# A decoder of two layers on one core: the prologue rebuilt

## The diff under test

- The large weight load has a semaphore of its own; the last four loads of x come right behind it and ahead of the bias rows, the rotary table and the output matrices of the state space block. Each consumer waits for the load that it needs.
- The two roots of a batch's norm lie side by side in one tile, and one power makes both.
- The two copies of the decay rows, formerly together ahead of the first step that was not among the first four loads' moments, are at two places: ahead of batch 6's moments, and ahead of batch 2's normalisation. The gain of the weights goes with the second.
- The sums that centre the weights move on TensorE from ahead of all batches to ahead of batch 2's T3, and their copies on ScalarE from ahead of all batches to T4.
- The first gate product moves on VectorE from T5 to T3.
- All engines have new orders, most different at the start.

```diff
     "POOL": (
-        "204315762164w0500w374172560001x332111224003313210022x111000332252117633322yy543344554z454777666556447775554446"
+        "013267546470w2305w1714605003032x1112122006331134200227x0110033221141335y223332y54455z6445477766556447775554446"
...
     "DVE": (
-        "203451027361461075435627w02640ww2074013050x006a0117500a21131011100b0011003000000b0020000002wx2002221c111221111"
+        "012306327154507642314567w010306ww70467020x0002a51145001a331110110020b01100000000b0020002w20000x012221c11226111"
...
-            sp.dma_start(W[:, early_w:W_N], w_in[:, early_w:W_N]).then_inc(weights_loaded, 16)
+            sp.dma_start(W[:, early_w:W_N], w_in[:, early_w:W_N]).then_inc(projections_loaded, 16)
+            for b in range(SLOTS, B):
+                load_x(b)
             sp.dma_start(rows[:, :], rows_in[early_r:R_N].partition_broadcast(128)).then_inc(weights_loaded, 16)
             sp.dma_start(rope[:, :], rope_in).then_inc(weights_loaded, 16)
             sp.dma_start(wc[:, :, :], wc_in.rearrange("p (b d) -> p b d", b=B)).then_inc(weights_loaded, 16)
-            for b in range(SLOTS, B):
-                load_x(b)
...
-                    if inner:
-                        ins = pool.tensor_tensor(rstd2[s.b][:, :], veps2[s.b][:, :], minus_half[:, :], ALU.pow)
-                        if s.L == "m":
-                            mark(ins)
-                    if s.L != "s1":
-                        ins = pool.tensor_tensor(rstd[s.b][:, :], veps[s.b][:, :], minus_half[:, :], ALU.pow)
-                    ins.then_inc(rstd_ready, 1)
+                    root, of = (both_rstd, both_veps) if s.L == "m" else (rstd2, veps2) if inner else (rstd, veps)
+                    exponent = minus_half[:, :, :] if s.L == "m" else minus_half[:, 0, :]
+                    pool.tensor_tensor(root[s.b], of[s.b], exponent, ALU.pow).then_inc(rstd_ready, 1)
...
-            rows_stored = False
             for s in order["DVE"]:
...
-                if not rows_stored and ((s.kind, s.q) != ("T1", 0) or s.b >= SLOTS):
-                    store_rows()
-                    rows_stored = True
+                if (s.kind, s.b, s.q) == ("T1", B - 2, 0):
+                    store_row(0)
+                if (s.kind, s.b, s.q) == ("T1", 2, 1):
+                    store_row(1)
+                    gain()
...
                                       dt[:, 2:3], None, ALU.mult).then_inc(misc_drained[m], 1)
+                    mark(dve.scalar_tensor_tensor(m_y2[s.b], m_zt[s.b], 1.0, m_zs[s.b], ALU.add, ALU.mult))
                 if s.kind == "T5":
-                    mark(dve.scalar_tensor_tensor(m_y2[s.b], m_zt[s.b], 1.0, m_zs[s.b], ALU.add, ALU.mult))
...
                 if s.kind == "T4":
+                    centre_weights()
                     m = free(s)
...
                 if s.kind == "T3":
+                    if s.b == 2:
+                        sum_weights()
```

More of the change, by code:

```diff
@@ L167 @@
     "PE": (
[L168 to L180, removed]
+        "++03+201210324651+435764756w7001036ww76+40027+++++0x0+002531a00451+aa1aa++aa1a+110+0100b01++1a+++bb00++++00bb0"
@@ new lines @@
+        "0002000200awb00b+a2a0axab000aaa122aa121c1aa1cc22aaaa1a1aa11+ba1a1cc11a1110ccb110310b1b0bb110bc301bbab1b00bb200"
+        "2aa23a2033200d0a3bba2b2badad3b2b2bc2b0b32dbd02122dd1221d00c++0013c0ccc3013c10cc00002c3c221a21122312211bbccabb1"
+        "01c033cbbccbaabaa0c00aa03cc3a0c0c3ada33caa323331aa2d3a13a2daaa31d3d3d13aad11a1dd20dd1102d203220212112c30bcdb22"
+        "cc21dccdc1dd011bbddd11bb11ddbbb0d1bb003bbca3002bb3b2ba3cba22bbaba2b23b232x3332232123da1d1da1c32xad201d0330dcdc"
+        "cdc0223ccc32+20012dcc11122cc033ccb3c3c33c33cc3c3c31d1bbc33ddbdbd332ddd33d2d3b3bddb221dd21dd1ddddd1d231223213c3"
@@ new lines @@
+        "2+23cc1ccy3+cc33c32d2+++23dd3dd222yyddd++33+43+45235343443e54+555e4fe4eezffee55eff44ff44f455e5+4444444445445e4"
+        "444ee4ee55eee45e4e4ee5f55ee55ee555efee55ee55ffeff554f4ff54ff5474ff++66yffe47ffzfff6ff4474777fh666447h57hee6hhg"
+        "4454eeeee6544h++h5ghe7+55g4545474gg4544547454fge7ffgfee47eefg45577f577h67e77e6767e776fh446ee4+4hh4g4hhf46hhe77"
+        "e5767hh77ee6e6e656h6e6e6e66e7e7ghh5e5gh55hh45hf5g5ghg5h54h5gf6g6g4g66h4h5g6f64f6fh6fg7gf7ff557gg45g5g75ffgggfg"
+        "g444775ge55777f7hh77hhf6e4ehff46fh77fffhhee67ff67eefh657e767766577657475674675g476gg66gg475h4574g55hghgh7hf657"
@@ L181 @@
+        "h7hh76h7h47gfhh56f6ff66hh6h6h6f6f666fhghh65hh66g5hgg56g76gg6g65gg7657gg75z7gg5gggggzgg7g77+676h7667+6hhhh+h6h+"
+        "+66hg767g6g67gg+gg7g7667676666"
     ),
     "DVE": (
-        "203451027361461075435627w02640ww2074013050x006a0117500a21131011100b0011003000000b0020000002wx2002221c111221111"
-        "111c1111011110110311042aa322aa32333ada2a22a3222302d012222000301000010300222122b2322b33bb00b3bbb300001330033332"
-        "33313313331111112020112013103c0cccccc1171116115000013ca202332022a222223x2212dx1ddd1d01200dd0d23212221311221303"
@@ new lines @@
+        "1111c1111011110011131072a3aa223a3322d3aa22aa30222432d021202200010310030000222215222233bb3bb003bbbb300003300331"
+        "332331331333113111202113001112c30ccc0ccc1111110101003ca20023222322a22x222312dd11dxd012d00dd0d23213221211221333"
+        "0b3333333311333b23333322121121232223c32231c33y3332d22332dyy3334342544453e54555f44ez55f444454554444444444544445"
+        "45545445555555555545545546y67z764e7777h66677e5he6eeeege445574465444g4444474fff77ff4777f77767776776f446444466f4"
+        "57777677666566666775555555455556646646646674555455774445557ehhhh46hh4hhe767657777767757457775g44gg54gg7557g55g"
@@ L190 @@
+        "g7657f7776476566f66666666656655665766677z77z577767h66776h6666g76667g77666676"
     ),
     "ACT": (
[L192 to L195, removed]
@@ L196 @@
-        "g7gee4ee576h556ee7h6eehhh6ghe6hhh5eeeehee56egeh54ghhhhggghf4hgggfhg4hf57fff4g7ff7ggggff7gggg7776f7777fe6efff77"
-        "ff67eeffh67756456656466576664h44hhhh6hhhh6gfhf6hhhhff65ghhhh5gg7gggg5g7g57g5gggg7gggg666hh6hh77gggg76767666"
+        "02310213456457670001aa1aa0000abb020a2bbaa1aaaa1aa1acc1aaaa1aaaab01bc03c0bbb0b0bb0bb20b3002200020bbbb2ddbbbbc01"
+        "0dd1210c3cc1cc31cc103cc111a3ca1111ccccaaaa3accaccaad2a31a2daaa1d2aaddd1aa0dddd022222202b2bd0221ddddbbddbbddbb3"
+        "bbb32bbb3b2caa2bb3bb33133331a1ca203033cccc031cc00ccd3c3ccccccccd3bb2ddddddddbb2d12dd1dd2dddd131313cc3cc22dd222"
@@ L198 @@
+        "dd334453335eeffee44ff4545e454e5eeee5eeeeefeeee5feeeeff4ff4ff4ff744f6f6f4ff7ffff45444hh444554hh4g57e554g57555eg"
+        "g7ee4ee7576h556e67heee6hhhh6gehhhee5eeh5ee6eegh54ghhhhfggg4hhfggghh4gff57ffg47ff7ggggff7gggg77677f777feefff77f"
+        "f667ff6ee57h766654664556667644h4hhhh6hhhh6ghff6hhhhff65ghhhh5g7ggggg5gg75g75gggg7gggg666hh6hh77gggg76767666"
     ),
     "POOL": (
-        "204315762164w0500w374172560001x332111224003313210022x111000332252117633322yy543344554z454777666556447775554446"
@@ L201 @@
-        "65775z76667766"
+        "013267546470w2305w1714605003032x1112122006331134200227x0110033221141335y223332y54455z6445477766556447775554446"
+        "655777z6676667"
     ),
     "SP": (
-        "waabbacacbbddccaaddbbaaccbdbdxc0c1ddeyf2efeeff3hhggeheghfgfeehfhfgg4hhgg576"
+        "waabbacacbbddccaadbdbaaxcc0bdbdccddy1ef3efeeff2hhggeheghfgfeehfhfgg4hh5gg76"
     ),
@@ L382, in decoder @@
         identb = sb("identb", [128, 128], BF16)
-        minus_half = sb("minus_half", [128, T])
+        minus_half = sb("minus_half", [128, 2, T])
         zero = sb("zero", [128, 1])
@@ L398, in decoder @@
         mv = each("mv", [128, T, 2])
[L399 to L402, removed]
+        both_veps = [v[:, :, :] for v in each("veps", [128, 2, T])]
+        both_rstd = [v[:, :, :] for v in each("rstd", [128, 2, T])]
+        veps2, veps = ([v[:, n, :] for v in both_veps] for n in range(2))
+        rstd2, rstd = ([v[:, n, :] for v in both_rstd] for n in range(2))
         xpT = both("xpT", [128, S])
@@ L503, in decoder @@
         max_moved = [[sem(f"max_moved{j}_{half}") for half in range(2)] for j in range(SLOTS)]
+        projections_loaded = sem("projections_loaded")
         weights_loaded = sem("weights_loaded")
@@ L706, in ahead @@
                 return new
-            pool.memset(minus_half[:, :], -0.5).then_inc(eps_set, 1)
+            pool.memset(minus_half[:, :, :], -0.5).then_inc(eps_set, 1)
             pool.memset(zero[:, :], 0.0).then_inc(eps_set, 1)
@@ L851, in _ @@
                     settle()
+                    if ahead(weights_loaded, 48):
+                        pool.wait_ge(weights_loaded, 48)
                     pool.tensor_tensor(m_base[s.b], m_base[s.b],
@@ L897, in _, with centre_weights @@
                 act.wait_ge(half_bias_ready, 1)
-            if ahead(weights_loaded, 64):
-                act.wait_ge(weights_loaded, 64)
+            if ahead(projections_loaded, 16):
+                act.wait_ge(projections_loaded, 16)
             if ahead(blocks_blank, len(blocks)):
                 act.wait_ge(blocks_blank, len(blocks))
[L902 to L906, removed]
```

(40 more changed lines are left out.)

## What the kernel has to compute

```python
xn = layernorm(layernorm(x)) * ln_g + ln_b           # the outer norm is the decoder's own
x_proj, z = split(xn @ W_in.T + b_in)
z = silu(z)
A_mean = exp(t * log_A).mean(channels)               # the decay, 16 states x 256 steps
B_proj = x_proj @ W_B.T * dt.mean()
x_mean = causal convolution of B_proj with A_mean, for each state
y = (x_mean @ W_C.T + D_skip * x_proj) * z
x = x + (y @ W_out.T + b_out + layernorm(x))
# then: cross attention, self attention with 8 experts, self attention, cross attention, MLP
```

## The kernel as it stood

| | before |
|---|---|
| median of 3 runs | 683.26 us (681.34 to 685.32) |
| profiled execution: its time, its span | 681.71 us, 679.9 us |
| PE (TensorE matmul) busy | 598.3 us, 88% |
| DVE (VectorE) busy | 516.1 us, 76% |
| ACT (ScalarE) busy | 436.9 us, 64% |
| POOL (GpSimd) busy | 187.2 us, 28% |
| 20 to 30 us: PE, DVE, ACT, POOL busy | 7.76, 3.19, 5.18, 8.98 us, granted PE clock 0.61 |
| 30 to 40 us: PE, DVE, ACT, POOL busy | 8.24, 3.69, 7.47, 9.46 us, granted PE clock 1.00 |
| 100 to 200 us: PE, DVE, ACT, POOL busy | 93.37, 80.42, 73.46, 16.23 us, granted PE clock 1.00 |

### One profiled run, no edit

The page is one execution under the profiler, slowest core; times in us unless marked ns, Lnnn a source line. Parts: engine busy times, 40 slices in busy tenths (PEclk is TensorE's granted clock), DMA queues, the critical chain, the costliest instruction groups (busy, mean ns, idle before and its releaser), DMA issues.

```text
span 679.9 us, 13366 instructions
## 1 busy us (share of the span) xinstructions
PE 598.3 (88%) x5035; PEld 408.1 (60%) x5081; DVE 516.1 (76%) x1468; ACT 436.9 (64%) x874; POOL 187.2 (28%) x351
## 2 busy tenths in 40 slices
PE   5686688998999999999888879998999998999876
PEld 1575434595775766865656534686755586875544
DVE  6459797878887878797867687768798956987672
ACT  4520446877787678776746347866877878568533
POOL 5998943021022001310422040103222201210310
PEclk9697989999999999999999999999999999999999
DMA  6800000000000000000000000000000000000000
GB/s 218 282 1 9 2 1 1 2 1 2 2 2 2 1 2 2 2 1 6 14 9 0 17 2 1 10 2 2 2 2 2 1 1 2 1 4 1 9 10 16
DMA packets 11528, 11.05 MB, mean 16 GB/s; under 512 B 4008, under 2 KB 10568, under 8 KB 11208
## 3 DMA queue, kind: packets, MB, share of 16 engines
q1 hardware_dynamic: 11464, 10.20, 4.7%
HBM read 8.86 MB, written 1.07 MB: 15 GB/s over the span
## 4 chain that ended last, share of the span: by engine, by line
PE 55%; DVE 27%; ACT 7%; POOL 7%; issue 3%; DMA 1%; another core or an unknown queue 0%; ACTq 0%; DVEq 0%; POOLq 0%
PE psA L1760 10%; PE psB L1747 8%; DVE negmax L1310 8%; PE psO L1694 7%; PE psB L1668 5%; PE psA L1648 4%; ACT P L1005 3%; PE psM L1627 2%; DVE negmax L1307 2%; PE psO L1685 2%; DVE QT L1298 1%; PE psM L1720 1%; PE psA L1643 1%; POOL rstd L791 1%; PE psM L1495 1%
## 5 line engine op out<-in xcount | busy, mean ns | idle before, releaser
L1005 ACT ACTIVATE P<-psB 128x512 f32<-128x512 f32 x320 | 178.0, 597 | 67.6 <-PE psB L1662 32.9
L1310 DVE TENSOR_REDUCE negmax<-psA 128x2 bf16<-128x512 f32 x256 | 165.0, 688 | 20.6 <-PE psA L1648 14.2
L1668 PE MATMUL psB<-QT,kz_s 128*128 128x256 bf16 x512 | 90.7, 274 | 6.3 <-ACT P L1005 2.8
L1012 ACT ACTIVATE P<-psB,W 128x256 f32<-128x256 f32 x160 | 66.3, 472 | 31.2 <-PE psB L1747 21.8
L1648 PE MATMUL psA<-kz_s,QT 128*128 128x512 bf16 x210 | 75.3, 384 | 9.2 <-DVE negmax L1310 5.7
L1694 PE MATMUL psO<-P,vp 128*32 128x256 f32 x1024 | 68.3, 385 | 3.6 <-ACT P L1005 3.4
L1760 PE MATMUL psA<-w,P 128*128 128x128 f32 x512 | 66.0, 278 | 0.7 <-DVE x L1387 0.4
L1668 PEld LDWEIGHTS psB<-QT,kz_s 128*128 128x128 bf16 x512 | 40.6, 98 | 42.3 <-ACT P L1005 17.5
L784 POOL TENSOR_SCALAR veps<-mv 128x2 f32<-128x2 f32 x40 | 9.8, 246 | 201.0 <-DVE mv L1117 200.4
L1747 PE MATMUL psB<-xnT,w 128*128 128x256 f32 x256 | 64.8, 384 | 0.3 <-ACT P L1005 0.2
L1760 PEld LDWEIGHTS psA<-w,P 128*128 128x128 f32 x512 | 61.4, 192 | 3.3 <-DVE negmax L1310 0.9
(11 more groups left out here) (252 smaller groups left out, 1158.8 us busy)
## 6 DMA issues: line engine op xcount, KB each, us to landing
P<-decay_rows SPq DMA_DIRECT2D x4, 512.0 KB, 5.9
w<-expert_w SPq DMA_DIRECT2D x2, 1024.0 KB, 9.8
x<-x SPq DMA_DIRECT2D x8, 128.0 KB, 5.7
QT<-spare SPq DMA_DIRECT2D x64, 4.0 KB
y<-base SPq DMA_DIRECT2D x8, 128.0 KB, 1.9
W<-weights SPq DMA_DIRECT2D x1, 940.0 KB, 6.2
rows<-bias_rows SPq DMA_DIRECT2D x1, 680.0 KB, 6.7
wc<-state_out SPq DMA_DIRECT2D x1, 512.0 KB, 8.9
```

The costliest lines, as they stand in the source:

```text
L1005: act.activation(P[:, p, :, :].rearrange("p a s -> p (a s)"), psB[:, s.u % B_BANKS, :], ACT.Exp, scale=LAYERS[s.L]["scale"]).then_inc(b_dr ...
L1012: ins = act.activation(P[:, p, f, :], psB[:, s.u % B_BANKS, f * S:f * S + S], ACT.Gelu, bias=bias[:, n:n + 1])
L1310: dve.tensor_reduce(maxima(s), ps.rearrange("p (h c) -> p h c", h=2), AX.X, ALU.max, negate=True).then_inc(a_drained[s.a % A_BANKS], 1)
L1668: ins = pe.matmul(ps[:, i * S:i * S + S], keys_of(s)[:, kv + i, kc * 128:kc * 128 + 128], QT[j][:, h // L["HB"], :], start=True, stop=True)
```

## A guess before measuring

In the first 90 us a chain through GpSimd, TensorE and VectorE was taken to bound the kernel, no engine being always full. About 7.5 us gained there, a little lost later: 683.3 - 7.3 = 676.0 us, range 671 to 681.5.

## On the chip

Run time stayed within half a per cent, up by 0.3%.

The changed kernel took 684.64 us (median of 20 runs, 680.01 to 689.22) beside 682.92 us for the kernel before (20 runs, 681.02 to 685.32). The ratio is 1.003 with a 95% interval of 1.0016 to 1.0043: no gain, and 0.3% slower. The 7.3 us that were forecast did not reach the end.

The account below looks back on a forecast made before the run.

Parts of the forecast that it names:

- The 7.3 us that were forecast: Whole program: the part of the roughly 7.5 us prologue gain expected at the end, 683.3 - 7.3 = 676.0 us.
- TensorE's first run: Prologue: TensorE's unbroken run of transposes and projections was to start at about 15 us instead of 22.93.
- the first base: Prologue: GpSimd's first base of the residual, estimated at 28.38 - 5.6 - 1.9 = 21 us.
- the convolution 7 to 8 us earlier: Prologue: the convolution, at 40.00 us before, was to gain 7 to 8 us from TensorE's earlier run.
- a lead of about 7.5 us at the first self attention score: End of the prologue: the first self attention scores, at 87.79 us before, were to come about 7.5 us earlier.
- the chain of waits: First 90 us: work passes between engines, none always full; GpSimd was said to hold it to its last blanking, 77.92 us.
- one power off each of eight batches: GpSimd in the prologue: one power fewer for each of eight batches was to save 5.6 us.
- GpSimd's 3.77 us of idle time: GpSimd's stop until 16.10 us in the prologue: about half of it, 1.9 us, was to go.
- most of the shift to reach the end: After the prologue: nearly the same order was to keep most of the 7.5 us, a little lost to new waits.
- The forecast's other side: Reordered attention steps collide where TensorE and VectorE alternate, losing the 7.5 us and 4 more: 687 us; slower given 0.07.

## Looking back

### Why the prediction was wrong

**The main cause.** The rebuilt prologue gave its gain, and the new late orders took it back, because they hold too few filler matmuls (matmuls that compute nothing) for the idle gaps that they leave on TensorE. The granted clock then fell to half, 1.2 GHz, for short stretches behind 320 us (0.50 from 574.5 to 577.5 us). The number: with the new orders unchanged and 78 fillers more in TensorE's own gaps the kernel took 677.07 us instead of 684.64, and the granted clock read 1.00 from 320 us to the end (0.94, 0.98 and 0.88 before that, in 320 to 400, 570 to 640 and 640 to 683 us). Worked out from those three clocks, TensorE spent about 9.6 + 2.8 + 10.3 = 23 us at half speed, which can cost at most half of that, 11 us; the fillers brought back 7 to 8. The changed kernel's own 20 executions point the same way: the one with the highest mean clock, 0.985, was the shortest, 680.01 us; the others had 0.965 to 0.977 and took 682.52 us or more.

**What the prediction said of the prologue: right in the end, too large in its parts.** It expected TensorE's first run at 15 us (14.75 measured), the first base at 21 (22.62), the convolution 7 to 8 us earlier (4.3), and a lead of about 7.5 us at the first self attention score (5.8, from 87.79 to 81.99). It had GpSimd hold the chain of waits up to there; after the change that chain lies on VectorE from 42 to 64 us, and GpSimd's share of the whole chain fell from 7% to 2%. From the first score to 140 us the lead grew to the 7.9 us that it then held up to 320. Part of this can itself be clock, for which the forecast had no term: in the first 140 us the mean granted clock was 0.93 before and 0.96 after, some 20 and 11 us at half speed. No run tells how much of the lead that is. With all late orders put back the lead of 7.8 us was still there at the end of the span, and the kernel took 674.94 us, 1.1 us under the forecast of 676.0.

**Two terms were mis-sized, in opposite directions.** The forecast took one power off each of eight batches, 5.6 us, as if the joint power took as long as one of the two. The power over four columns took 1.03 us and more where the powers over two columns took 0.70 each, so the saving is about 0.35 us a batch, under 3 us in all. Of GpSimd's 3.77 us of idle time the forecast took off half, 1.9 us; in the kernel after GpSimd shows no idle time between 8.36 us and its first base, so all 3.77 went. The base moved by 5.8 us (28.38 to 22.62) where 7.5 were forecast, and the second error made up for a part of the first.

**One wait was overlooked.** In both orders TensorE meets a context projection ahead of the convolution, and this first step of a later layer waits for all expert and MLP weights. Before, TensorE came to it at 38.16 us and did not wait. After, it came about 7 us earlier and was idle for 1.82 us until the last load was in, and the convolution, at a granted clock of 0.66 from 30 to 40 us, took 4.16 us instead of 2.84. The forecast moved the convolution by as much as the start of TensorE's run; but the way from that start to the convolution grew from 17.1 us (22.93 to 40.00) to 21.0 (14.75 to 35.73). This is read from the trace; no run moved that step.

**The step that failed** is "I expect most of the shift to reach the end, with a little lost to new waits in the reordered middle", resting on "the same work in nearly the same order". The forecast had no term for the filler matmuls, the plus signs in TensorE's order. They went from 113 to 53, which the order strings show, and in this kernel they carry time: the kernel before with nothing changed but the sparse late fillers took 693.91 us instead of 682.15. The forecast's other side, attention steps that collide, was the smaller part of the loss. It is the part that filling the gaps didn't bring back: by the ratios to the kernel before, 0.9883 with the old late orders and 0.9923 with the new orders and filled gaps, about 0.4% or 2.7 us; the intervals of the two ratios (0.9849 to 0.9916 and 0.9893 to 0.9953) overlap a little, so its size is uncertain. The traces place it between 430 and 475 us at full clock; which engine's new order makes it was not tried.

**Where the first test of this cause misled.** Putting the old fillers ahead of the same steps of the new orders gave 684.82 us, no gain, although there were 84 late fillers again instead of 24. Most of the low clock in the middle stayed (0.96 in 320 to 400 us, 0.98 in 570 to 640), because gaps were now ahead of other steps: 2.11 us idle at 574 us, with no filler there. Behind 640 us the clock did come back, 1.00 instead of 0.88, and there 2.0 us of the trace with it; why the median over ten executions shows no gain at all stays open. So the count of fillers did not settle it: 84 at the old places gave nothing, 102 at the gaps of the new order gave 1.1%.

The Trainium skill ("TensorE: Matmul & The Clock Gate", section "A second HAM failure mode: psum-queue depth-cycling") tells of a kernel in which frequent small idle times between groups of matmuls made the clock swing between its two levels. The traces here agree: the longest single idle time of TensorE shortly before a fall behind 320 us was 2.12 us (at 389 us), and filling such gaps kept the clock up.

### What to carry to other kernels

When a kernel carries filler matmuls, a new order needs a new set of them: after each reordering list TensorE's idle gaps from the trace and the granted clock by stretch, and place fillers by the gaps of this order, not by the steps or the count of the old one. A gain at the front of a program should be followed through the trace by one line that runs many times: its first and last start show where the lead is lost. And a change that is compared by its end time alone can hide a good part (here 8 us) behind a bad one of the same size.

### What the runs showed of the hardware

- Work that computes nothing shortened the program: 78 matmuls of 0.38 us each (five in a row took 1.25), in gaps, saved 7 to 8 us while the granted clock behind 320 us rose to 1.00; taking 60 out of the kernel before cost 10.8 us by the ratio.
- GpSimd's power over two columns took 0.70 us (128x2), over four 1.03 us (128x4): worked out from these two, about 0.37 us for the instruction and 0.16 us a column.
